# Moving a group's value projections, taps and silu into its own softmax and weight phase

## The chip, the cores and the metric

The kernel runs on all 8 cores of one Trainium2 chip, as one program without exchange between the cores. Core 2b + i computes rows 128 i to 128 i + 127 of the result for batch entry b. The metric is the device time in microseconds of the slowest core.

## The reference, cut to what matters

A decoder block with three sublayers, each followed by a layer norm. The first is a gated slot attention over 256 tokens with 16 heads of width 128, and nearly all of the time goes there:

```python
q = short_conv(h @ Wq, cq); k = short_conv(h @ Wk, ck)      # four taps, then silu
v = short_conv(h @ Wv, cv); w = l2norm(short_conv(h @ Ww, cv))
g = log_sigmoid(h @ Wf1 @ Wf2); beta = sigmoid(h @ Wb)
# per head, step t:
Sk = Sk * exp(g_t) + k_t (x) (beta_t w_t)
Sv = Sv * exp(g_t) + (beta_t w_t) (x) v_t
o_t = softmax(q_t Sk * SCALE) @ Sv
o = o * rsqrt(mean(o*o) + EPS) * norm_w * sigmoid(h @ Wg1 @ Wg2 + bg2);  out = o @ Wo
```

The second sublayer is a mixture by token number (four small gated experts), the third a routed mixture of two out of six experts, whose weights together are the tile that the program calls the mixture weights.

## The kernel before, in words

The 16 heads are worked in G = 4 groups of NS = 4. All tiles of a group are 128 partitions by N = 1024 columns (4 heads by 256 tokens). The recurrence over time is not run step by step: logits and weights are built over LEVELS = 8 levels of a binary tree of time blocks.

A group needs twelve pieces of projection, two halves for each of six kinds: 0 and 1 are the mixing keys w (`T_W`), 2 and 3 the keys, 4 and 5 the queries, 6 and 7 the values (`T_V`), 8 and 9 the decay, 10 and 11 the output gate. `pe_piece` (L531) writes one piece with TensorE into the PSUM bank `J[0]` (even pieces) or `J[1]` (odd pieces). For kinds 0 to 3 ScalarE copies it out with the last of the four taps (`act_tap`, L936), VectorE adds the other three (`dve_taps`, L1176, six instructions of 255, 254 and 253 columns), and ScalarE applies silu (`act_silu`, L944).

Order of the work (each engine's stream is written out by hand; semaphores count, nothing is planned at run time):

- **Setup.** The pieces of group 0 in the order `FIRST`, with the sigmoids, the norm of w and the diagonal logits. It ends with `diagonal(0)` on TensorE, `bw_product` and `first_logits` on VectorE.
- **Level phase of group h.** At each level TensorE forms key-query pairs (L696), transposes (L714) and level logits (L733), GpSimd carries the decays one level on (L1502, L1510) and adds logits (L1533), ScalarE gathers and copies, VectorE masks (L1256) and scales (L1273). Between levels stands one piece of group h + 1, so that group h + 1 is projected a group ahead.
- **Softmax phase.** TensorE transposes the logits (L758), VectorE takes row maxima, ScalarE the exponentials (L1106), TensorE transposes back (L767). Here the last two pieces of group h + 1, its values, are fitted in: piece 6 ahead of the transposes back, piece 7 in four steps between them (`pe_value_step`, L563).
- **Weight phase.** The products of the levels go in the order `W_ORDER` = 3, 2, 5, 4, 6, 1, 7, 8 (k = 1 to 8) through four banks, `WB`. VectorE selects each near level into `ws_t` (L1329, semaphore `wsl`), ScalarE places that into `wd_t` (L1124), copies level 7 (L1127) and the cross weights (L1130). A bank is written again only when its reader is done: the product k waits for `wsl` at 7h + k - 3 for k = 4 to 7. The transposes of the values (`values`, L635) come after k = 5, and ScalarE copies them out (`act_values`, L982). After k = 8 and the norm of the next w (`w_norms`, L608) come the output products (L827, L830), which wait for the copied values, `wd_t` and `wx_t`.
- **Turn to the next group.** ScalarE loads another table and takes logarithm and exponential of the norm of w; VectorE's `bw_product` (L1220) waits for these, and GpSimd's first decays (L1510) wait for `bw_product`.
- **Tail.** After group 3 the last output product with `Wo`, the norms and the two mixtures.

SP issues all loads. The weights of kind `which` for group h + 2 are loaded when the pieces of group h + 1 have read theirs. The mixture weights lie over the projection weights in `wts`, so they are loaded when the last projection is done, in group 2.

Of the kernel before, what the change touches and what calls it, by code (L numbers as in the profile page):

```python
# [31 lines left out]
P = 128  # L32
# [55 lines left out]
CONV_PIECES = 8  # L88
PIECES = 12
ORDER = (0, 1, 2, 3, 4, 5, 8, 9, 10, 11, 6, 7)  # L90
# [49 lines left out]
def build(nc, a):  # L140
# [165 lines left out]
    proj = sem("projected")  # L306
    y0 = sem("first_tap")
# [149 lines left out]
    FIRST_DONE = [max(FIRST.index(2 * k), FIRST.index(2 * k + 1)) + 1 for k in range(6)]  # L457
# [3 lines left out]
    def _(sp):  # L461
# [34 lines left out]
        for which in sorted(range(6), key=lambda k: FIRST_DONE[k]):  # L496
            sp.wait_ge(proj, FIRST_DONE[which])
            load_kind(1, which)
# [4 lines left out]
        def body(h, par, n, last, ahead):  # L503
# [3 lines left out]
            if ahead:  # L507
                for which in sorted(range(6), key=kind_done):
# [16 lines left out]
        sp.dma_start(ctx_sb, a["w_ctx"]).then_inc(d_tail[1], 16)  # L525
        sp.wait_ge(ln_x, LN_BLOCKS)
# [4 lines left out]
    def pe_piece(pe, h, i, bank=None):  # L531
# [4 lines left out]
        elif i < 2:  # L536
            if h > 0:
                pe.wait_ge(cvt, 3 * HP * (CONV_PIECES * h - 1 + i))
            if i == 1 and h > 2:
                pe.wait_ge(wo_a, h - 2)  # L540
        elif i < 6 or h == 0:
            pe.wait_ge(cvt, 3 * HP * (CONV_PIECES * h + i - 1))
        elif i < CONV_PIECES:
            pe.wait_ge(sgd, 4 * h + i - 3)
        elif i < CONV_PIECES + 2:
            pe.wait_ge(cvt, 3 * HP * (CONV_PIECES * h + i - 3))
        else:
            pe.wait_ge(sgd, 4 * h + i - CONV_PIECES - 1)
# [14 lines left out]
    def pe_value_step(pe, h, n):  # L563
        i, which = 2 * T_V + 1, T_V
        if n == 0:
            pe.wait_ge(d_w[which], 16 * (h + 1))
            pe.wait_ge(sgd, 4 * h + i - 3)
        j, c = n // DC, n % DC
        o = which * KIND_COLS + (c * NS + HP + j) * P
        mm = nc.tensor.matmul(J[1][:, j * T:(j + 1) * T], wts[:, o:o + P], x_t[:, c * T:(c + 1) * T],  # L570
                              start=(c == 0), stop=(c == DC - 1))
        if n == HP * DC - 1:
            mm.then_inc(proj, 1)
# [3 lines left out]
    def _(pe):  # L577
# [67 lines left out]
        pe.wait_ge(d_cst, 32)  # L645
        keep_warm(7)
# [28 lines left out]
        def body(h, par, n, last, ahead):  # L675
# [7 lines left out]
            def wo_pieces():  # L683
                if not last:
                    pe.wait_ge(cvt, 3 * HP * CONV_PIECES * (h + 2))
# [75 lines left out]
            piece(2 * T_V)  # L761
# [3 lines left out]
            for i in range(NBLK):  # L765
# [890 lines left out]
```

## Time and profile before

| | |
|---|---|
| median of 3 runs | 301.71 us (300.83 to 301.79) |
| the profiled execution | 301.62 us, span of its slowest core 299.8 us |
| spans of the other cores | 295.6 to 298.1 us |
| busy: TensorE, VectorE, ScalarE, GpSimd | 276.5, 214.6, 198.5, 148.8 us |
| mean granted clock of TensorE | 0.983 |

Busy times are sums over stages with different limits, and a TensorE that is busy is not at its peak. In the 40 equal slices of the span TensorE shows 9 tenths or more in nearly all; VectorE and ScalarE lie between 4 and 9. The cores do the same work and differ by a shift that they have from the setup on. All times below are of core 0, the slowest.

### The profile page before, as it was taken

To read this page: it belongs to the slowest core of one execution; us is meant where nothing else is said; L and a number is where in the kernel's file an instruction comes from. 1 tells how busy PE (TensorE), PEld (TensorE's weight loads), DVE (VectorE), ACT (ScalarE), POOL (GpSimd) and SP (SyncE) were. 2 spreads that over 40 slices of the span, in tenths; PEclk is the share of its full clock that TensorE was granted. 3 is DMA by queue.
4 is the path that set the end of the run, shared out by engine and by line. 5 is a ranking of instruction groups with operands and counts; after the bars stand their busy time and mean duration, and the time that the engine had idled before them with its cause. 6 is when DMAs were issued, how large, how long until landed. Compare 5 with 4: busy or idle time off the path is not lost. (4 is left out here: it accounts for less than half of the span.)

```text
span 299.8 us, 6363 instructions; the slowest of 8 cores (295.6 to 299.8 us)
## 1 busy us (share of the span) xinstructions
PE 276.5 (92%) x2428; PEld 240.9 (80%) x2428; DVE 214.6 (72%) x456; ACT 198.5 (66%) x352; POOL 148.8 (50%) x123
## 2 busy tenths in 40 slices
PE   6999799999999899999999999999987898999593
PEld 5687678998878799978879998888876797878492
DVE  1387579995789999767989996699845655544552
ACT  1278989848879986687987848889863627023160
POOL 0004079931795994339499841595998350000000
PEclk9999999999999999999999999999999799999869
DMA  7967572222203222130030000003840000000000
GB/s 171 313 190 189 142 212 71 72 70 72 72 3 71 72 64 69 45 104 5 2 141 0 2 1 0 4 2 118 233 189 2 0 4 0 0 2 1 0 1 17
DMA packets 6254, 20.45 MB, mean 68 GB/s; under 512 B 832, under 2 KB 1360, under 8 KB 5968
## 3 DMA queue, kind: packets, MB, share of 16 engines
q1 hardware_dynamic: 6224, 20.05, 22.9%
q8 instruction: 19, 0.31, 0.4%
q14 instruction: 11, 0.09, 0.1%
HBM read 19.90 MB, written 0.15 MB: 67 GB/s over the span
## 5 line engine op out<-in xcount | busy, mean ns | idle before, releaser
L1187 DVE SCALAR_TENSOR_TENSOR pre<-j,taps_t,pre 128x255 f32<-128x255 f32 (+2 forms) x192 | 77.5, 472 | 15.7 <-ACT pre L941 15.7
L555 PE MATMUL j<-x_t,wts 128*128 128x256 f32 x232 | 57.3, 392 | 4.7 <-DVE pre L1187 2.9
L555 PEld LDWEIGHTS j<-x_t,wts 128*128 128x128 f32 x232 | 43.6, 196 | 14.4 <-issue 9.0
L1533 POOL TENSOR_TENSOR s_t<-s_t,tm_t 128x512 f32<-128x512 f32 x28 | 36.1, 1291 | 22.5 <-DVE tm_t L1273 22.4
L941 ACT ACTIVATE pre<-j,taps_t 128x256 f32<-128x256 f32 x64 | 26.8, 476 | 13.6 <-PE j L555 13.6
L1552 POOL TENSOR_TENSOR ap_t<-a_t,lev 128x512 f32<-128x512 f32 x16 | 21.1, 1340 | 27.5 <-ACT a_t L1109 27.5
L733 PE MATMUL s<-am_t,rt_t 128*128 128x128 f32 x224 | 29.7, 276 | 0.8 <-DVE am_t L1256 0.4
L1273 DVE TENSOR_TENSOR tm_t<-s,lev 128x512 f32<-128x512 f32 x28 | 19.3, 689 | 13.2 <-PE s L733 13.2
L733 PEld LDWEIGHTS s<-am_t,rt_t 128*128 128x128 f32 x224 | 27.4, 192 | 1.5 <-DVE am_t L1256 1.2
L1569 POOL TENSOR_TENSOR sm<-sm 128x2 f32<-128x2 f32 (+1 forms) x3 | 2.0, 656 | 51.3 <-DVE sm L1392 51.3
L1069 ACT ACTIVATE rt_t<-t 128x512 f32<-128x512 f32 x28 | 16.4, 585 | 15.5 <-PE t L714 15.5
L696 PEld LDWEIGHTS m<-pre,ap_t 128*128 128x128 f32 x192 | 24.6, 191 | 1.7 <-issue 1.0
L696 PE MATMUL m<-pre,ap_t 128*128 128x128 f32 x192 | 25.4, 275 | 0.0
L1510 POOL TENSOR_TENSOR lev<-lev 128x512 f32<-128x512 f32 x20 | 24.8, 1239 | 0.0
L1502 POOL TENSOR_TENSOR lev<-lev 128x512 f32<-128x512 f32 x20 | 22.9, 1144 | 0.0
L1485 POOL TENSOR_TENSOR pre<-pre,beta_b 128x1024 f32<-128x1024 f32 x4 | 11.4, 2845 | 22.8 <-ACT rt_t L965 22.3
L1041 ACT ACTIVATE lev<-lev 128x1024 f32<-128x1024 f32 x20 | 22.4, 1122 | 0.0
L1077 ACT ACTIVATE a_t<-lev 128x512 f32<-128x512 f32 x24 | 15.3, 638 | 6.5 <-POOL lev L1510 5.4
L1256 DVE TENSOR_TENSOR am_t<-m,cst 128x512 f32<-128x512 f32 x24 | 16.4, 683 | 1.8 <-issue 0.9
L992 ACT ACTIVATE ap_t<-pre 128x512 f32<-128x512 f32 x24 | 15.1, 630 | 3.7 <-PE m L696 3.7
L946 ACT ACTIVATE pre<-pre 128x1024 f32<-128x1024 f32 x16 | 16.2, 1054 | 0.1
L1510 POOL TENSOR_TENSOR lev<-bw_t,pre 128x512 f32<-128x512 f32 x4 | 6.1, 1518 | 19.9 <-DVE bw_t L1220 19.9
(207 smaller groups left out, 594.1 us busy)
## 6 DMA issues: line engine op xcount, KB each, us to landing
wts<-in_w_proj SPq DMA_DIRECT2D x16, 512.0 KB, 4.3
wts<-in_w_mix SPq DMA_DIRECT2D x1, 2259.0 KB, 11.7
wts<-in_w_low SPq DMA_DIRECT2D x8, 256.0 KB, 2.7
beta_b<-beta_scratch SPq DMA_DIRECT2D x4, 512.0 KB, 5.1
wo_t<-in_w_o SPq DMA_DIRECT2D x4, 512.0 KB, 8.6
pre<-in_w_ctx SPq DMA_DIRECT2D x1, 1024.0 KB, 9.8
cst<-in_consts SPq DMA_DIRECT2D x1, 608.0 KB, 10.3
lev<-in_w_setup SPq DMA_DIRECT2D x1, 272.0 KB, 6.3
```

The costliest lines, as they stand in the source:

```text
L555: mm = nc.tensor.matmul(out, wts[:, o:o + P], x_t[:, c * T:(c + 1) * T], start=(c == 0), stop=(c == DC - 1))
L696: mm = nc.tensor.matmul(out[:, b * P:(b + 1) * P], left_stationary(keys, kl_t, b, l), right_of_batch(queries, b, l), start=True, stop=True)
L733: mm = nc.tensor.matmul(out[:, b * P:(b + 1) * P], buf(rt_t, l)[:, b * P:(b + 1) * P], buf(am_t, l)[:, b * P:(b + 1) * P], start=True, sto ...
L941: nc.scalar.activation(pt(par, which)[:, s * T:(s + 1) * T], J[i % 2][:, j * T:(j + 1) * T], ACT.Copy, scale=tap_col(h, s, which, TAPS - 1 ...
L1041: nc.scalar.activation(kept_pair(l, u), kept_pair(l - 1, u), ACT.Copy).then_inc(kpt, 1)
L1069: nc.scalar.activation(buf(rt_t, l), TP[l % 2][:, :], ACT.Copy).then_inc(rts, 1)
L1187: nc.vector.scalar_tensor_tensor(y[:, n:T], J[i % 2][:, j * T:(j + 1) * T - n], tap_col(h, s, which, TAPS - 1 - n), y[:, n:T], ALU.mult, A ...
L1273: nc.vector.tensor_tensor(compact(buf(tm_t, l), l), compact(SP_[l % 2][:, :], l), decay, ALU.mult).then_inc(sms, 1)
L1502: nc.gpsimd.tensor_tensor(halves(p_of(par, l), u)[:, :, 1, :], hp[:, :, 1, :], hp[:, :, 0, u - 1:u].to_broadcast([P, N // (2 * u), u]), AL ...
L1510: nc.gpsimd.tensor_tensor(halves(q_of(par, l), u)[:, :, 0, :], halves(qv, u)[:, :, 0, :], hp[:, :, 1, u - 1:u].to_broadcast([P, N // (2 * ...
L1533: nc.gpsimd.tensor_tensor(dst, dst, src, ALU.add).then_inc(sas, 1)
L1552: nc.gpsimd.tensor_tensor(compact(ap_t[:, k % APS * HALF:(k % APS + 1) * HALF], l), right(a_t[:, :], l), p_right(par, l), ALU.mult).then_i ...
```

## The change

The values of a group are no longer projected a group ahead but in the softmax phase of the group itself. The setup loses pieces 6 and 7 (`FIRST`), and so does every group's order (`PIECES` 12 to 10). `pe_value_step` now makes both halves, at the two places at which the values of group h + 1 stood, and in group 3 too, where nothing stood. The first tap of half 0 goes to VectorE (`dve_value_first`), that of half 1 stays on ScalarE (`act_value_tap`); VectorE's taps are split: half 0's first pair after the row maxima, its second pair among the scaled probabilities, and the last eight instructions between the second and the third selection. The silu of the values comes after those of w, keys and queries, and the transposes of the values after k = 7 instead of k = 5. VectorE copies level 7 in ScalarE's place. The mixture weights are loaded when the copy of level 7 of the last group is done, and the weights of the values of group h + 1 when the values of group h are projected. Two warming matmuls of group 3 go.

```diff
@@ ORDER and FIRST
-ORDER = (0, 1, 2, 3, 4, 5, 8, 9, 10, 11, 6, 7)
+ORDER = (0, 1, 2, 3, 4, 5, 8, 9, 10, 11)
...
-    FIRST = [0, 1, 2, 3, 8, 4, 9, 5, 10, 11, 6, 7]
+    FIRST = [0, 1, 2, 3, 8, 4, 9, 5, 10, 11]
...
@@ SP
+            if not last:
+                sp.wait_ge(vpd, 2 * h + 2)
+                load_kind(h + 1, T_V)
...
-                sp.wait_ge(o_d, 2 * (G - 1))
-                sp.dma_start(wts[:, 0:X_COLS], a["w_mix"]).then_inc(d_tail[2], 16)
...
+        sp.wait_ge(vpd, 2 * G)
+        sp.wait_ge(w7s, G)
+        sp.dma_start(wts[:, 0:X_COLS], a["w_mix"]).then_inc(d_tail[2], 16)
@@ TensorE
+        pe.wait_ge(sgd, 2)
         keep_warm(7)
         diagonal(0)
...
-            piece(2 * T_V)
+            for n in range(HP * DC):
+                pe_value_step(pe, h, 0, n)
...
-                if i in VALUE_STEPS and not last:
-                    pe_value_step(pe, h + 1, VALUE_STEPS.index(i))
+                if i in VALUE_STEPS:
+                    pe_value_step(pe, h, 1, VALUE_STEPS.index(i))
...
-            if last:
-                keep_warm(2, out=WB[0])
...
-                if k == 5:
+                if k == 7:
                     values(h, par)
@@ ScalarE
-        first_tap(6)
         nc.scalar.preload_act_table_set("silu_and_others")
         act_silu(act, 0, 0, T_Q)
...
-        first_tap(7)
...
+            act_value_tap(act, h, par)
             nc.scalar.preload_act_table_set("silu_and_others")
             if not last:
                 act_silu(act, h + 1, nxt, T_W)
-                act_tap(act, h + 1, nxt, 2 * T_V, ORDER.index(2 * T_V))
-            act_silu(act, h, par, T_V)
-            if not last:
                 act_silu(act, h + 1, nxt, T_K)
                 act_silu(act, h + 1, nxt, T_Q)
-                act_tap(act, h + 1, nxt, 2 * T_V + 1, ORDER.index(2 * T_V + 1))
+            act_silu(act, h, par, T_V)
             act_values(act, h)
...
-            act.wait_ge(w_d, 9 * h + 8)
-            nc.scalar.activation(wd_t[0:P // 2, :].rearrange("p (i t) -> p i t", t=P)[:, :, P // 2:P],
-                                 WB[7][0:P // 2, :].rearrange("p (i t) -> p i t", t=P // 2), ACT.Copy).then_inc(w7s, 1)
@@ VectorE
+            dve_value_first(dve, h, par)
+            dve_value_taps(dve, h, par, 0, (1,))
             dve.wait_ge(at_d, 2 * h + 1)
             nc.vector.tensor_copy(a_t[:, 0:HC], MP[0][:, :]).then_inc(ats[0], 1)
             scaled_probs(AP_VECTOR[0], 0)
+            dve_value_taps(dve, h, par, 0, (2,))
...
-                if k == 3 and not last:
-                    dve_taps(dve, h + 1, nxt, 2 * T_V)
+                if k == 2:
+                    dve_value_taps(dve, h, par, 0, (3,))
+                    dve_value_taps(dve, h, par, 1, range(1, TAPS))
+            dve.wait_ge(w_d, 9 * h + 8)
+            nc.vector.tensor_copy(wd_t[0:P // 2, :].rearrange("p (i t) -> p i t", t=P)[:, :, P // 2:P],
+                                  WB[7][0:P // 2, :].rearrange("p (i t) -> p i t", t=P // 2)).then_inc(w7s, 1)
             if not last:
                 qk_product(h + 1, nxt)
-                dve_taps(dve, h + 1, nxt, 2 * T_V + 1)
                 qk1_product(h + 1, nxt)
```

Line numbers shift by up to some 40 in the changed program. The first place is the end of the setup on ScalarE: the gate's sigmoids, then before the change the first tap of piece 6 (L941), the table load, the silu of the queries and the table load for the logarithms. Before:

```order
L959 ACTIVATE pre<-s,taps_t 128x256 [waits projected]
L959 ACTIVATE pre<-s,taps_t 128x256
L941 ACTIVATE pre<-j,taps_t 128x256 [waits projected]
L941 ACTIVATE pre<-j,taps_t 128x256
L1021 ACT_TABLE_LOAD
L946 ACTIVATE pre<-pre 128x1024 [waits taps_added]
L1023 ACT_TABLE_LOAD
L971 ACTIVATE rt_t<-m,sm 128x512 [waits w_norm_summed]
```

The same place in the changed program:

```order
L982 ACTIVATE pre<-s,taps_t 128x256 [waits projected]
L982 ACTIVATE pre<-s,taps_t 128x256
L1043 ACT_TABLE_LOAD
L969 ACTIVATE pre<-pre 128x1024 [waits taps_added]
L1045 ACT_TABLE_LOAD
L994 ACTIVATE rt_t<-m,sm 128x512 [waits w_norm_summed]
```

The pair of first taps, and the wait for piece 6 with it, is gone from ahead of the table load.

The second place is VectorE in the weight phase, from the second selection on (L1329 before, L1367 now; the shape tells the level: 128x128x2 is k = 2, 128x16x16 k = 3). Before:

```order
L1329 COPY_PREDICATED ws_t<-msk,t 128x128x2 [waits level_weights,near_weights_selected]
L1329 COPY_PREDICATED ws_t<-msk,t 128x16x16 [waits level_weights,near_weights_selected]
L1187 SCALAR_TENSOR_TENSOR pre<-j,taps_t,pre 128x255 [waits first_tap] x2
L1187 SCALAR_TENSOR_TENSOR pre<-j,taps_t,pre 128x254 [waits taps_added] x2
L1187 SCALAR_TENSOR_TENSOR pre<-j,taps_t,pre 128x253 [waits taps_added] x2
L1329 COPY_PREDICATED ws_t<-msk,s 128x32x8 [waits level_weights,near_weights_selected]
L1329 COPY_PREDICATED ws_t<-msk,s 128x8x32 [waits level_weights,near_weights_selected]
L1329 COPY_PREDICATED ws_t<-msk,t 128x256 [waits level_weights,near_weights_selected]
L1209 TENSOR_TENSOR tm_t<-pre 128x1024 [waits silu_done]
```

The same place in the changed program:

```order
L1367 COPY_PREDICATED ws_t<-msk,t 128x128x2 [waits level_weights,near_weights_selected]
L1208 SCALAR_TENSOR_TENSOR pre<-j,taps_t,pre 128x253 [waits value_taps_added] x2
L1208 SCALAR_TENSOR_TENSOR pre<-j,taps_t,pre 128x255 [waits value_first_tap_by_scalar] x2
L1208 SCALAR_TENSOR_TENSOR pre<-j,taps_t,pre 128x254 [waits value_taps_added] x2
L1208 SCALAR_TENSOR_TENSOR pre<-j,taps_t,pre 128x253 [waits value_taps_added] x2
L1367 COPY_PREDICATED ws_t<-msk,t 128x16x16 [waits level_weights,near_weights_selected]
L1367 COPY_PREDICATED ws_t<-msk,s 128x32x8 [waits level_weights,near_weights_selected]
L1367 COPY_PREDICATED ws_t<-msk,s 128x8x32 [waits level_weights,near_weights_selected]
L1367 COPY_PREDICATED ws_t<-msk,t 128x256 [waits level_weights,near_weights_selected]
L1373 COPY wd_t<-t 64x8x64 [waits level_weights]
L1245 TENSOR_TENSOR tm_t<-pre 128x1024 [waits silu_done]
```

Eight taps now stand ahead of the third selection, where six stood behind it, and the copy of level 7 follows the last selection.

The third place is TensorE in the weight phase, from the product k = 5 on (`s<-ap_t` with 64x32; k = 6 is `t<-ap_t,bw_t`, k = 7 the one with 64x64, k = 8 the one with 128x128; L635 and L648 are the transposes of the values). Before:

```order
L781 MATMUL s<-ap_t,lev 64x32 [waits near_weights_selected,probs_scaled_by_vector]
L635 MATMUL m<-cst,pre 128x128 [waits probs_scaled_by_vector,value_silu_done]
L635 MATMUL m<-cst,pre 128x128 x7
L781 MATMUL t<-ap_t,bw_t 64x32 [waits near_weights_selected,probs_scaled]
L808 MATMUL t<-ap_t,lev 64x64 [waits near_weights_selected,probs_scaled]
L812 MATMUL s<-ap_t,lev 128x128 [waits near_weights_selected,probs_scaled]
L608 MATMUL s<-rt_t,ones_f 128x512 [waits near_weights_selected,w_squared]
```

The same place in the changed program:

```order
L794 MATMUL s<-ap_t,lev 64x32 [waits near_weights_selected,probs_scaled_by_vector]
L794 MATMUL t<-ap_t,bw_t 64x32 [waits near_weights_selected,probs_scaled]
L821 MATMUL t<-ap_t,lev 64x64 [waits near_weights_selected,probs_scaled]
L648 MATMUL m<-cst,pre 128x128 [waits probs_scaled_by_vector,value_silu_done]
L648 MATMUL m<-cst,pre 128x128 x7
L825 MATMUL s<-ap_t,lev 128x128 [waits near_weights_selected,probs_scaled]
L621 MATMUL s<-rt_t,ones_f 128x512 [waits near_weights_selected,w_squared]
```

The transposes of the values moved behind the products k = 6 and k = 7.

## Rows read from the trace of the kernel before

**Rows 1.** Page, part 1: busy time, share of the span and instructions of TensorE.

```profile
PE 276.5 (92%) x2428; PEld 240.9 (80%) x2428; DVE 214.6 (72%) x456; ACT 198.5 (66%) x352; POOL 148.8 (50%) x123
```

**Rows 2.** Timeline, ScalarE, end of setup: start, duration, work [idle before <- releaser].

```profile
30.76 0.84 ACT L941 ACTIVATE pre<-j,taps_t 128x256 f32<-128x256 f32 x2 [0.47 <-PE j L555]
31.62 1.28 ACT L1021 ACT_TABLE_LOAD   x1
```

**Rows 3.** Timeline, TensorE, end of setup and third level of group 0.

```profile
28.83 3.62 PE L555 MATMUL j<-x_t,wts 128*128 128x256 f32 x16
34.21 1.97 PE L555 MATMUL j<-x_t,wts 128*128 128x256 f32 x8 [1.76 <-DVE pre L1187]
...
52.14 1.97 PE L555 MATMUL j<-x_t,wts 128*128 128x256 f32 x8 [0.17 <-DVE pre L1187]
```

**Rows 4.** Timeline, VectorE and GpSimd, end of setup.

```profile
37.69 1.22 DVE L1220 TENSOR_TENSOR bw_t<-pre,rt_t 128x1024 f32<-128x1024 f32 x1 [1.79 <-ACT rt_t L976]
...
38.99 1.53 POOL L1510 TENSOR_TENSOR lev<-bw_t,pre 128x512 f32<-128x512 f32 x1 [9.04 <-DVE bw_t L1220]
```

**Rows 5.** Timeline, VectorE, softmax and weight phase of group 2.

```profile
188.88 0.69 DVE L1309 COPY a_t<-m 128x512 f32<-128x512 f32 x1 [2.26 <-PE m L767]
...
193.59 0.76 DVE L1329 COPY_PREDICATED ws_t<-msk,t 128x256 f32<-128x256 uint8 x1 [0.38 <-PE t L781]
194.52 0.46 DVE L1329 COPY_PREDICATED ws_t<-msk,t 128x256 f32<-128x256 uint8 x1 [0.18 <-PE t L781]
194.87 2.41 DVE L1187 SCALAR_TENSOR_TENSOR pre<-j,taps_t,pre 128x255 f32<-128x255 f32 x6
...
205.37 1.22 DVE L1220 TENSOR_TENSOR bw_t<-pre,rt_t 128x1024 f32<-128x1024 f32 x1
```

**Rows 6.** Timeline, TensorE, softmax and weight phase of group 2.

```profile
184.29 1.04 PE L758 MATMUL t<-cst,s_t 128*128 128x128 f32 x8
...
196.21 1.09 PE L635 MATMUL m<-cst,pre 128*128 128x128 f32 x8
197.24 1.13 PE L781 MATMUL t<-ap_t,bw_t 128*64 128x32 f32 x32
198.19 1.12 PE L808 MATMUL t<-ap_t,lev 128*64 128x64 f32 x16
```

**Rows 7.** Timeline, ScalarE, weight phase of group 2 and turn to group 3.

```profile
197.34 1.09 ACT L982 ACTIVATE vc_t<-m 128x512 f32<-128x512 f32 x2 [0.33 <-PE m L635]
199.25 1.28 ACT L1124 ACTIVATE wd_t<-ws_t 64x512 f32<-64x512 f32 x2 [0.82 <-DVE ws_t L1329]
...
201.05 0.58 ACT L1130 ACTIVATE wx_t<-s 128x512 f32<-128x512 f32 x1
...
204.10 1.15 ACT L976 ACTIVATE rt_t<-rt_t 128x512 f32<-128x512 f32 x2
```

**Rows 8.** Timeline: weight phase of group 0, then turn from group 1 to 2.

```profile
80.17 0.75 DVE L1329 COPY_PREDICATED ws_t<-msk,t 128x256 f32<-128x256 uint8 x1 [0.33 <-PE t L781]
83.21 1.09 PE L635 MATMUL m<-cst,pre 128*128 128x128 f32 x8
...
147.07 1.15 ACT L976 ACTIVATE rt_t<-rt_t 128x512 f32<-128x512 f32 x2
149.09 1.22 DVE L1220 TENSOR_TENSOR bw_t<-pre,rt_t 128x1024 f32<-128x1024 f32 x1
```

**Rows 9.** Timeline, TensorE, softmax and weight phase of group 3.

```profile
232.08 1.06 PE L758 MATMUL t<-cst,s_t 128*128 128x128 f32 x8 [1.71 <-DVE s_t L1298]
...
248.87 0.68 PE L827 MATMUL m<-vc_t,wd_t 128*128 128x128 f32 x4 [1.36 <-ACT wx_t L1130]
```

**Rows 10.** Windows, group 3: length, busy of PE, PEld, DVE, ACT, POOL, clock, DMA.

```profile
236.00:238.00 2.00, 2.00 (x22) 1.77 (x23) 1.36 (x5) 1.57 (x2) 0.85 (x1) 0.50 0.00 0
```

**Rows 11.** DMA issue of the mixture weights (KB, us to landing), their first reader.

```profile
wts<-in_w_mix SPq DMA_DIRECT2D x1, 2259.0 KB, 11.7
263.30 0.15 DVE L1417 CAST sm<-wts 128x1 uint32<-128x1 f32 x1
```

More of the change, by code:

```diff
@@ L87 @@
 TAP_OF = {T_W: 2, T_K: 0, T_Q: 1, T_V: 2}
[L88 to L90 removed]
+CONV_PIECES = 6
+PIECES = 10
+ORDER = (0, 1, 2, 3, 4, 5, 8, 9, 10, 11)
 def kind_done(which):
@@ L451, in build @@
     block = block.__enter__()
-    FIRST = [0, 1, 2, 3, 8, 4, 9, 5, 10, 11, 6, 7]
+    FIRST = [0, 1, 2, 3, 8, 4, 9, 5, 10, 11]
+    STEADY = (T_W, T_K, T_Q, T_G, T_S)
     FIRST_BANK = {8: TP[0], 9: TP[1], 10: SP_[0], 11: SP_[1]}
     which_of = lambda i: i // 2
-    FIRST_DONE = [max(FIRST.index(2 * k), FIRST.index(2 * k + 1)) + 1 for k in range(6)]
+    FIRST_DONE = {k: max(FIRST.index(2 * k), FIRST.index(2 * k + 1)) + 1 for k in STEADY}
     @block.sync
@@ L495, in _ @@
         load_beta(0)
-        for which in sorted(range(6), key=lambda k: FIRST_DONE[k]):
+        for which in sorted(STEADY, key=lambda k: FIRST_DONE[k]):
             sp.wait_ge(proj, FIRST_DONE[which])
@@ L507, in body @@
             if ahead:
-                for which in sorted(range(6), key=kind_done):
+                for which in sorted(STEADY, key=kind_done):
                     sp.wait_ge(proj, PIECES * (h + 1) + kind_done(which))
                     load_kind(h + 2, which)
+            if not last:
+                sp.wait_ge(vpd, 2 * h + 2)
+                load_kind(h + 1, T_V)
             if h == G - 2:
@@ L1017, in _ @@
         first_tap(5)
-        for i in range(CONV_PIECES, PIECES):
+        for i in range(8, 12):
             first_sigmoid(i)
-        first_tap(6)
         nc.scalar.preload_act_table_set("silu_and_others")
@@ L1098, in body @@
                 nc.scalar.preload_act_table_set("sigmoid_and_others")
-                for i in range(CONV_PIECES, PIECES):
+                for i in range(8, 12):
                     act_sigmoid(act, h + 1, nxt, i, ORDER.index(i))
@@ L1173, in _, with dve_value_first, dve_value_taps @@
                                  ACT.Gelu, bias=b1_sb[0:fn, ch:ch + 1]).then_inc(fge, 1)
+    def dve_value_first(dve, h, par):
+        dve.wait_ge(vpd, 2 * h + 1)
+        for j in range(HP):
+            nc.vector.tensor_scalar(pt(par, T_V)[:, j * T:(j + 1) * T], J[0][:, j * T:(j + 1) * T],
+                                    tap_col(h, j, T_V, TAPS - 1), None, ALU.mult).then_inc(vfd, 1)
+    def dve_value_taps(dve, h, par, half, taps):
+        done = 3 * HP * (2 * h + half)
+        for n in taps:
+            for j in range(HP):
+                s = half * HP + j
+                y = pt(par, T_V)[:, s * T:(s + 1) * T]
+                if n == 1:
+                    dve.wait_ge(vfa if half else vfd, HP * (h + 1))
+                else:
+                    dve.wait_ge(vct, done + HP * (n - 2) + j + 1)
+                nc.vector.scalar_tensor_tensor(y[:, n:T], J[half][:, j * T:(j + 1) * T - n],
+                                               tap_col(h, s, T_V, TAPS - 1 - n), y[:, n:T],
+                                               ALU.mult, ALU.add).then_inc(vct, 1)
     def dve_taps(dve, h, par, i, taps=range(1, TAPS)):
@@ L1227, in first_logits @@
                                         bw_t[:, half * HC:(half + 1) * HC], ALU.mult).then_inc(s0s, 1)
-        for i in range(2 * T_Q, 2 * T_V + 1):
+        for i in range(2 * T_Q, 2 * T_Q + 2):
             dve_taps(dve, 0, 0, i)
```

50 lines of the change are left out of this document (33 added, 17 removed).

## The prediction

> **What bounds the kernel now.** I read the busy shares first. TensorE is busy for 92% of the span [rows 1], so the first thought is that only its work counts, and the change moves its work without making less of it. The next view, the timeline of each engine stage by stage, corrects that: at the seams TensorE is held by others. At the end of the setup it finishes pieces 6 and 7 at about 32.4 us, sits 1.76 us until VectorE has added the taps of piece 6, and at 52.14 it waits for taps again [rows 3]. Both rows show the same thing: from there on a chain over the other engines sets the pace. `bw_product` waits 1.79 us for ScalarE's exponentials, and GpSimd's first decay waits for `bw_product` [rows 4]. At the turn between groups it is the same chain: in group 2 ScalarE's exponentials end at 204.10 + 1.15 = 205.25 [rows 7] and VectorE's `bw_product` starts at 205.37 [rows 5], so the two are even. In group 1 VectorE is the later one: 149.09 against 148.22 [rows 8]. In group 3 TensorE waits 1.71 us for the last logits and 1.36 us for the cross copy of ScalarE [rows 9]. So the kernel has to be costed seam by seam, not by TensorE's sum.
>
> **Setup.** The change takes `first_tap(6)` and its wait from ScalarE. Today ScalarE is idle for 0.47 us, from 30.29 on, and works until the table load at 31.62 [rows 2]. Without that the load starts at 30.29: 1.33 us sooner. Everything behind it is in one chain (silu of the queries, table, logarithms, exponentials, `bw_product`, GpSimd, gathers, taps), so all of it moves by the same amount. TensorE loses the whole of 28.83 to 34.21 [rows 3], 5.4 us, but can't use it, since it meets that chain again at 52.14 at the latest. VectorE's six taps of piece 7 and ScalarE's pair for it go as well; they stood in slots that nobody waited for. On SP's queue one load less stands ahead of the residual's, on which VectorE waits there, so that wait doesn't grow. I take **-1.35 us**; the bounds are -0.5 (if something hidden sits under the chain) and -5.4.
>
> **Softmax phase.** VectorE has 2.26 us of idle time before its copy of the probabilities [rows 5]. The new first taps and the first pair of taps are four instructions; at the pace of the taps, (2.41 - 0.1)/6 = 0.385 us each [rows 5], they need 1.6 us from the moment half 0 is projected, and fit, barely. The second pair, 0.8 us, goes into the 0.4 us in which VectorE waits for ScalarE and into VectorE's slack ahead of the second selection, which waits 0.38 us for TensorE [rows 5]. TensorE does the same work at the same places as before in groups 0 to 2. I cost this phase at nothing there; without the cover it would be 0.4 us in each group.
>
> **Weight phase, groups 0 to 2.** Two things change on the path.
> First, the transposes of the values start after k = 6 and k = 7, which are 0.95 and 1.06 us long [rows 6]: 2.0 us later. From the start of the transposes ScalarE then needs 1.13 us until it can copy, and 1.09 + 1.28 + 0.58 us and the hand-overs for values, placing and cross weights [rows 7]: 4.1 us, without the idle 0.82 and without the copy of level 7, which leaves it. Today the cross copy ends at 201.63, 5.4 us after the transposes start. That makes 2.0 + 4.1 - 5.4 = **+0.7 us**, even if nobody waits.
> Second, k = 7 writes the bank that the third selection reads (it waits for `wsl` at 7h + 4), and the third selection now stands behind eight taps. In group 2 the second selection starts at 193.59; the taps follow 0.65 us later and take 8 x 0.385 = 3.1, the third selection 0.46 [rows 5]: with the signal, k = 7 may start at 197.85. TensorE, with k = 6 in the place of the transposes, gets there at 196.21 + 0.95 = 197.16 [rows 6]: a wait of **0.7 us**. In group 0 the same sum gives 80.17 + 4.26 = 84.43 against 83.21 + 0.95 = 84.16 [rows 8]: 0.27 us. Behind the waiting k = 7 stand the transposes, and behind them ScalarE's copies, the exponentials and `bw_product`.
> Group 2: 0.7 + 0.7 = +1.4. Group 0: 0.7 + 0.27, about +0.95. In group 1 the chain has 0.87 us of room, since VectorE loses six taps ahead of `bw_product`; only TensorE's output products move, by less than 0.7: I take +0.5, between 0 and +1.4. The sum for the three is **+2.85**, between 0 and +4.2 (three times group 2's).
>
> **Group 3.** Here the values are new work for TensorE, two pieces with no counterpart. In group 2 the second selection starts 193.59 - 184.29 = 9.30 us after the transposes of the logits [rows 5, 6]; in group 3 that is 241.38, and a little sooner, as ScalarE has no sigmoids ahead of its exponentials: 241.1. From there: 4.26 to k = 7, 1.06 for it, 4.1 for the copies, 0.1 for the signal: output products at 250.65 against 248.87 [rows 9]. **+1.8 us**; the bounds are +0.4 (the filler alone, if the block of taps is hidden) and +3.
>
> **Loads.** The mixture weights are issued after VectorE's copy of level 7 of group 3. By the sum above k = 7 ends at 246.4; a copy of 512 columns from PSUM takes 0.69 us [rows 5], the load 11.7 [rows 11]: about 258.9. Their first reader is at 263.30 today [rows 11] and later then. Cost nothing; a transfer twice as long would block VectorE. The weights of the values have a whole group's time.
>
> **Sum:** 301.62 - 1.35 + 2.85 + 1.8 = 304.9 us. The profiled execution, 301.62, is 0.09 below the median, so no correction. A difference of 0.3%, 0.9 us, is about what a measurement of this kernel can tell from none.
>
> **Rivals.**
> *The block is hidden.* If the eight taps and the later transposes end inside ScalarE's idle time (0.33 and 0.82 us [rows 7]), nothing is left but the setup and the filler of group 3: 301.62 - 1.35 + 0.6 = 300.9. For it: the margins are tenths of a microsecond. Against it: the idle 0.82 is counted already, and eight taps are 0.8 us longer than six and stand ahead of the third selection.
> *TensorE sets the setup.* At the end of the setup 5.4 us of its time go [rows 3]; if ScalarE's chain weren't there, the gain would be 5.4 instead of 1.35 and the time 304.9 - 4.05 = 300.85, not slower; it decides from a gain of 3.8 us on. Against it: the 1.79 us that `bw_product` waits [rows 4]. The Trainium skill (Perfetto Trace Analysis, Optimization Strategies) asks to keep the matmul engine as busy as possible, and by that rule the change is good, since it fills TensorE's gaps in group 3; the trace bears it out in the middle of the groups, not at the seams.
> *The clock falls in group 3.* Today TensorE is granted half its clock, 1.2 GHz, in 236 to 238 [rows 10], after an idle 1.71 us and a stretch paced by ScalarE [rows 9]. In the changed kernel the values fill that stretch, so I expect full clock there; but TensorE then waits about 1 us before k = 7 and 2 us before the output products. If the clock falls there, two to three microseconds of dense work go at half speed: +1.3, 306.2. The Trainium skill (TensorE: Matmul & The Clock Gate, HAM oscillation) tells of kernels in which repeated waits of the array bring back the lower clock; it speaks against the change, and 306.2 would be the time by it.
>
> **How the numbers follow.** Forecast 0.59, hidden block 0.13, TensorE in the setup 0.07, clock 0.18; 0.03 for the rest (a late load, up to +5). The predicted time is the forecast's, 304.9; its own range, with the waits at 0 to 0.7 in each group and the setup at up to -2.5, is 302.6 to 306.2. Leaving out most of the two rivals below it, the range is 301.9 to 306.9. Faster: half of each of the two lower rivals, 0.10. Same: the other half and a little of the forecast, 0.14. Slower: 0.76.
>
> **What would show it.** Right: on ScalarE the table load at the end of the setup directly behind the sigmoids, and `bw_product` of group 0 near 36.3; on TensorE an idle time of 0.3 to 0.8 us before k = 7 that a selection ends; cross copies that end about 4.1 us after the transposes start; output products of group 3 waiting over 1.5 us for ScalarE; full clock in the softmax phase of group 3. Wrong: no wait before k = 7, or a turn between groups that doesn't grow, or a setup shorter by over 2.5 us. Each of these can be read by itself.

## The result and the profile after

The changed kernel took 305.84 and 305.94 us; two more executions, in which a pair of cores ran at a mean clock of 0.90 and took some 320 us, are left out, as are such executions of every run below, and such cores of a profile. The kernel before has a median of 301.75 there. The ratio is **1.0166, 95% interval 1.0119 to 1.0213**: slower by 3.6 to 6.4 us. The forecast's 304.9, against the 301.71 that it was made from, is a ratio of 1.0106, just under that interval; the clock rival's 306.2 is 1.0149, inside it.

The first view is the list of cores of the changed kernel: span and mean granted clock of TensorE.

```profile
core 0: 300.6 us, clock 0.988
core 1: 300.9 us, clock 0.988
core 2: 299.1 us, clock 0.987
core 3: 301.2 us, clock 0.982
core 4: 300.7 us, clock 0.988
core 5: 303.8 us, clock 0.982
core 6: 302.9 us, clock 0.976
core 7: 300.6 us, clock 0.988
```

The metric is the slowest core, and that is now core 5; before it was core 0, with 299.8. Cores 5 and 6 stand out, and their clocks are among the three lowest (core 3's is as low, at no cost). So the comparison has to be made by stage and by core. The table gives the time between two events that every core has: ScalarE's first sigmoid of the setup, TensorE's first transpose of the logits of each group (T0 to T3), its first output product of group 3 (O3), and the end. All are starts read from the timeline, the end is the span; medians of the eight cores, with the extremes where they matter.

| stretch, us | before | after | difference | forecast |
|---|---|---|---|---|
| sigmoids to T0 | 42.27 (42.26 to 42.29) | 40.94 (40.92 to 40.95) | -1.33 | -1.35 |
| T0 to T1 | 55.09 (55.07 to 55.49) | 56.30 (56.29 to 56.31) | +1.21 | +0.95 |
| T1 to T2 | 57.61 (57.56 to 58.17) | 57.99 (57.98 to 58.00) | +0.38 | +0.5 |
| T2 to T3 | 47.62 (47.59 to 47.79) | 48.90 (48.79 to 48.94) | +1.28 | +1.4 |
| T3 to O3 | 16.50 (16.36 to 16.79) | 18.47 (18.46 to 18.49) | +1.97 | +1.8 |
| O3 to the end | 50.7 (50.7 to 50.9) | 50.7; cores 5 and 6: 52.3, 52.2 | 0; +1.6 on two | 0 |

On the typical core the sum is +3.5 us, and the forecast said +3.3. Beyond that there is the last line: two cores lose 1.6 us, and one of them is the slowest.

**Setup.** ScalarE on core 5, answering [rows 2]: start, duration, work.

```profile
28.96 1.57 ACT L982 ACTIVATE pre<-s,taps_t 128x256 f32<-128x256 f32 x4
30.55 1.28 ACT L1043 ACT_TABLE_LOAD   x1
```

The table load stands directly behind the sigmoids; the pair of taps and its wait are gone. `bw_product` starts 7.66 us after the sigmoids, in place of 8.97.

**Weight phase of group 2**, core 5: TensorE, then VectorE, then ScalarE, answering [rows 5 to 7].

```profile
184.19 1.04 PE L772 MATMUL t<-cst,s_t 128*128 128x128 f32 x8
...
197.58 1.12 PE L821 MATMUL t<-ap_t,lev 128*64 128x64 f32 x16 [0.58 <-DVE ws_t L1367]
198.62 1.09 PE L648 MATMUL m<-cst,pre 128*128 128x128 f32 x8
...
202.76 0.68 PE L840 MATMUL m<-vc_t,wd_t 128*128 128x128 f32 x4 [0.44 <-ACT wx_t L1146]
```

```profile
193.36 0.75 DVE L1367 COPY_PREDICATED ws_t<-msk,t 128x256 f32<-128x256 uint8 x1
193.90 3.18 DVE L1208 SCALAR_TENSOR_TENSOR pre<-j,taps_t,pre 128x253 f32<-128x253 f32 x8
197.01 0.42 DVE L1367 COPY_PREDICATED ws_t<-msk,t 128x256 f32<-128x256 uint8 x1
...
206.34 1.22 DVE L1256 TENSOR_TENSOR bw_t<-pre,rt_t 128x1024 f32<-128x1024 f32 x1 [2.71 <-ACT rt_t L999]
```

```profile
197.12 1.06 ACT L969 ACTIVATE pre<-pre 128x1024 f32<-128x1024 f32 x1 [2.00 <-DVE pre L1208]
...
202.02 0.60 ACT L1146 ACTIVATE wx_t<-s 128x512 f32<-128x512 f32 x1
```

TensorE waits 0.58 us for the third selection before k = 7, at 4.22 us after the second selection (the forecast: 4.26). The cross copy ends at 202.62, 4.0 us after the transposes of the values start (4.1). `bw_product`, which was even with ScalarE in this group, now waits 2.71 us for it: ScalarE's chain sets the turn. And there is a line that the forecast does not have: the silu of the values runs from 197.12 to 198.18, between the taps and the transposes. It ends 0.44 us ahead of them, so here k = 7 still holds them.

**Group 3**, TensorE on core 5, answering [rows 9].

```profile
233.02 1.06 PE L772 MATMUL t<-cst,s_t 128*128 128x128 f32 x8 [1.70 <-DVE s_t L1333]
...
246.31 1.12 PE L821 MATMUL t<-ap_t,lev 128*64 128x64 f32 x16 [0.79 <-DVE ws_t L1367]
247.36 1.09 PE L648 MATMUL m<-cst,pre 128*128 128x128 f32 x8
...
251.50 0.68 PE L840 MATMUL m<-vc_t,wd_t 128*128 128x128 f32 x4 [2.15 <-ACT wx_t L1146]
```

Windows of core 5, then of core 0, answering [rows 10] (busy time of PE, PEld, DVE, ACT, POOL; granted clock; DMA share; GB/s):

```profile
250.00:254.00 4.00, 2.50 (x14) 2.54 (x15) 0.80 (x2) 2.76 (x5) 0.00 (x0) 0.77 0.87 276
254.00:258.00 4.00, 4.00 (x22) 3.77 (x21) 1.54 (x3) 1.36 (x4) 0.00 (x0) 0.80 0.73 302
```

```profile
250.00:254.00 4.00, 4.00 (x31) 3.85 (x32) 1.22 (x2) 2.24 (x3) 0.00 (x0) 1.00 1.05 397
254.00:258.00 4.00, 3.42 (x20) 2.89 (x19) 2.80 (x6) 1.70 (x3) 0.00 (x0) 1.00 0.06 18
```

The half clock of [rows 10] in the softmax phase is gone: core 5 has 1.00 in 234 to 238. On core 5 it falls later, in the output products behind the two waits; on core 0, with the same waits, it does not. The load of the mixture weights (DMA share) runs beside it on both.

### The profile page after: what moved, and what is told of

It is laid out like the page before. It is cut to its first block and busy times, and to the rows that moved or that the text cites. A ratio compares the mean times of both kernels' runs of the same rounds, so it can differ in the third digit from the quotient of the medians.

```text
span 303.8 us, 6357 instructions; the slowest of 8 cores (299.1 to 303.8 us)
## 1 busy us (share of the span) xinstructions
PE 275.9 (91%) x2424; PEld 240.2 (79%) x2424; DVE 218.9 (72%) x468; ACT 193.4 (64%) x340; POOL 152.0 (50%) x123
## 5 line engine op out<-in xcount | busy, mean ns | idle before, releaser
L1223 DVE SCALAR_TENSOR_TENSOR pre<-j,taps_t,pre 128x255 f32<-128x255 f32 (+1 forms) x144 | 58.1, 472 | 14.0 <-ACT pre L954 14.0
L564 PE MATMUL j<-x_t,wts 128*128 128x256 f32 x192 | 47.9, 394 | 3.7 <-DMA wts<-in_w_proj 1.9
L564 PEld LDWEIGHTS j<-x_t,wts 128*128 128x128 f32 x192 | 36.4, 197 | 12.2 <-issue 7.7
L954 ACT ACTIVATE pre<-j,taps_t 128x256 f32<-128x256 f32 x48 | 20.0, 473 | 13.9 <-PE j L564 13.9
L1526 POOL TENSOR_TENSOR pre<-pre,beta_b 128x1024 f32<-128x1024 f32 x4 | 15.7, 3936 | 24.1 <-DMA beta_b<-beta_scratch 23.7
L1208 DVE SCALAR_TENSOR_TENSOR pre<-j,taps_t,pre 128x255 f32<-128x255 f32 (+2 forms) x48 | 19.7, 474 | 0.1
L583 PE MATMUL j<-x_t,wts 128*128 128x256 f32 x64 | 17.3, 383 | 0.0
```

What stands on the lines that cost most here:

```text
L564: mm = nc.tensor.matmul(out, wts[:, o:o + P], x_t[:, c * T:(c + 1) * T], start=(c == 0), stop=(c == DC - 1))
L583: mm = nc.tensor.matmul(J[half][:, j * T:(j + 1) * T], wts[:, o:o + P], x_t[:, c * T:(c + 1) * T], start=(c == 0), stop=(c == DC - 1))
L954: nc.scalar.activation(pt(par, which)[:, s * T:(s + 1) * T], J[i % 2][:, j * T:(j + 1) * T], ACT.Copy, scale=tap_col(h, s, which, TAPS - 1 ...
L1208: nc.vector.scalar_tensor_tensor(y[:, n:T], J[half][:, j * T:(j + 1) * T - n], tap_col(h, s, T_V, TAPS - 1 - n), y[:, n:T], ALU.mult, ALU. ...
L1223: nc.vector.scalar_tensor_tensor(y[:, n:T], J[i % 2][:, j * T:(j + 1) * T - n], tap_col(h, s, which, TAPS - 1 - n), y[:, n:T], ALU.mult, A ...
```

## The experiments

Theory A is the forecast's: the wait before k = 7 is on the path with its whole length, as the transposes stand behind it. Theory B came with the silu's line: VectorE's eight taps and ScalarE's silu set the transposes of the values, and k = 7's wait lies beside them.

**Taps behind the third selection.**

```diff
-                if k == 2:
+                if k == 3:
                     dve_value_taps(dve, h, par, 0, (3,))
                     dve_value_taps(dve, h, par, 1, range(1, TAPS))
```

> The changed kernel with the block of eight value taps behind the third selection of the weight phase instead of ahead of it, so that k = 7 finds its bank free. Theory A (the forecast's own): the wait before k = 7 (0.59 us in group 0, 0.79 us in group 3 on core 5) is on the path. Without it the output products start 0.6 to 0.8 us sooner in each group, counted from the group's transposes of the logits: from 18.57 to about 17.9 us, in group 3 from 18.47 to 17.7; in all 2 to 2.7 us less. Theory B: VectorE's taps and the silu behind them set the transposes of the values, and the wait before k = 7 only fills time that would be spent waiting for the silu. Then the wait before k = 7 goes, the third selection's 0.43 us moves ahead of the taps, the silu ends 0.43 us later, a wait of the transposes for ScalarE takes its place, and the lengths stay within 0.15 us; the time stays within 0.5 us.

On core 1, group 0, VectorE and then TensorE:

```profile
75.64 0.76 DVE L1367 COPY_PREDICATED ws_t<-msk,t 128x256 f32<-128x256 uint8 x1
76.58 0.46 DVE L1367 COPY_PREDICATED ws_t<-msk,t 128x256 f32<-128x256 uint8 x1 [0.17 <-PE t L794]
76.92 3.19 DVE L1208 SCALAR_TENSOR_TENSOR pre<-j,taps_t,pre 128x253 f32<-128x253 f32 x8
```

```profile
79.07 1.12 PE L821 MATMUL t<-ap_t,lev 128*64 128x64 f32 x16
81.26 1.09 PE L648 MATMUL m<-cst,pre 128*128 128x128 f32 x8 [1.06 <-ACT pre L969]
```

The wait before k = 7 is gone, and TensorE waits 1.06 us for ScalarE's silu in its place. From the transposes of the logits to the output products it takes 18.92 us in place of 18.57, in group 3 18.67 in place of 18.47. The run is read by these lengths alone; it has no time to set beside the others. Theory A falls. B named the new wait, but missed the size, a loss of 0.35 (0.2 in group 3) where it had 0 to 0.15. The third selection has to wait 0.17 us for TensorE itself, so the taps start 1.28 us after the second selection, not 0.54: 0.74 later, and the silu with them. Of that, 0.44 falls into the time in which k = 7 used to hold the transposes (group 2 of the changed kernel: the silu ends at 198.18, they start at 198.62); the rest, 0.3 and the silu's signal, is the loss. So in the changed kernel k = 7 holds the transposes by 0.44 us less the signal, not by the 0.6 that it waits; the silu stands right behind.

**The same with the silu in halves.**

```diff
-        nc.scalar.activation(pt(par, which), pt(par, which), ACT.Silu).then_inc(vsl if which == T_V else sil, 1)
+            for half in range(2):
+                act.wait_ge(vct, 3 * HP * (2 * h + half + 1))
+                y = pt(par, which)[:, half * HC:(half + 1) * HC]
+                nc.scalar.activation(y, y, ACT.Silu).then_inc(vsl, 1)
...
```

On TensorE, the first four transposes of the values then wait for the first half alone.

> The run with the taps behind the third selection, and beside that the silu of the values in two halves, the first half as soon as its own taps are added. Theory B (VectorE's taps and the silu behind them set the transposes of the values): the last silu takes about 0.55 in place of 1.06 us, so TensorE's wait for it (1.06 us in group 0 of that run) falls to about 0.5, and the output products start 0.5 us sooner, 18.4 us after the transposes of the logits in place of 18.92, in group 3 18.15 in place of 18.67. If something else on TensorE sets them, they stay at 18.9.

Core 1, group 0, TensorE and ScalarE:

```profile
82.58 1.12 PE L822 MATMUL t<-ap_t,lev 128*64 128x64 f32 x16
83.63 1.37 PE L649 MATMUL m<-cst,pre 128*128 128x128 f32 x8
```

```profile
83.66 0.63 ACT L972 ACTIVATE pre<-pre 128x512 f32<-128x512 f32 x1 [1.71 <-DVE pre L1213]
```

From the transposes of the logits to the output products it takes 18.07 us in place of 18.92, in group 3 17.82: less by 0.85 us, more than the 0.5 expected; the rows show why: the transposes of the first half run while the second silu does. It is 0.5 to 0.65 under the changed kernel. B holds: with k = 7 out of the way, what ends last is the taps and the silu. Moving the block and cutting the silu are one mend; the first alone makes it worse, and the second alone was not run. Its time was 302.5 and 302.66 beside 299.46 to 301.64 of the kernel before.

This run also tells something of the clock. TensorE has no wait before k = 7 or before the transposes of the values, and still three cores take 52.3 to 52.6 us from O3 to the end. Core 3, TensorE and windows:

```profile
246.53 0.68 PE L841 MATMUL m<-vc_t,wd_t 128*128 128x128 f32 x4 [2.15 <-ACT wx_t L1151]
```

```profile
246.00:250.00 4.00, 3.47 (x22) 3.50 (x23) 1.29 (x3) 2.26 (x3) 0.00 (x0) 0.74 0.89 380
```

So the wait before the output products is enough for a fall; the one before k = 7 is not needed.

**Level 7 back on ScalarE.**

```diff
+            act.wait_ge(w_d, 9 * h + 8)
+            nc.scalar.activation(wd_t[0:P // 2, :].rearrange("p (i t) -> p i t", t=P)[:, :, P // 2:P],
...
-            nc.vector.tensor_copy(wd_t[0:P // 2, :].rearrange("p (i t) -> p i t", t=P)[:, :, P // 2:P],
...
```

> The changed kernel with the copy of level 7 back on ScalarE, ahead of the cross copy. If ScalarE's chain sets the output products in every group, they start 0.58 us later in each (the length of that copy), counted from the transposes of the logits: 18.57 to 19.15, in group 3 18.47 to 19.05; the time grows by 1.7 to 2.3 us, to about 308. If VectorE's bw_product sets the turn of the groups, the output products still move by 0.58 but the length from one group's transposes to the next one's stays or falls, since VectorE is free of a copy of 0.70 us; then only group 3's 0.58 shows in the time.

```profile
88.25 0.59 ACT L1146 ACTIVATE wd_t<-t 64x512 f32<-64x512 f32 x1
88.74 0.58 ACT L1149 ACTIVATE wx_t<-s 128x512 f32<-128x512 f32 x1
```

Above, ScalarE on core 1: the copy costs 88.74 - 88.25 = 0.49. The output products come 0.48 later in every group (19.05, in group 3 18.95), and every length between groups grows by 0.46 to 0.49: ScalarE's chain is the path, and this part of the change helps the new order. Its time was 306.77 and 306.78, where about 308 was expected; the lengths grew by 1.9 us in all, but no core on which the clock falls started as late as core 5 of the changed kernel. A side result: the wait before the output products of group 3 is 2.62 us in place of 2.15, and now six cores of eight take 52.3 to 52.6 from there to the end.

**Level 7 on VectorE in the kernel before** (the same move, there).

> The kernel before with only one part of the change: VectorE copies level 7. By the forecast's sum ScalarE's chain after the transposes of the values shrinks by 0.58 us in every group: output products from 17.54 to about 17.0 us after the transposes of the logits in groups 0 and 2, and from 16.5 to 15.9 in group 3. In group 1 VectorE is the later one and has 0.7 us more to do: 0 to +0.7 there. In all -0.9 to -1.7: 300.0 to 300.8. Rival: VectorE, which has six value taps of the next group in that phase, is late with the copy and with bw_product, and the turn grows by up to 0.7 us in each of three groups: up to 303.5.

In group 2 nothing on any core, and nothing in group 0 on the quietest: 17.54, as before. There TensorE goes from the norms to the output products without a wait, so ScalarE's copy was not on their path, and `bw_product` then hangs on VectorE. In group 3, where TensorE waits for ScalarE, it was worth 0.55: 15.72 on the two cores at full clock, against 16.28 for the kernel with fillers, below. The other six cores took 16.13 to 17.32 there, so the typical core gained nothing. On four cores T0 to T1 took 56.8, 1.7 more (last section). It took 303.14 and 303.56 beside 300.44 to 304.2 of the kernel before: no gain.

**Fillers in group 3, too many.** A filler is a product of constants on TensorE that nobody reads.

```diff
+                if k == 7 and last:
+                    pe.wait_ge(apv, vector_products(h, 8))
+                    keep_warm(6, out=MP[0])
...
+            else:
+                keep_warm(16, out=WB[0])
+
             pe.wait_ge(vcs, 2 * h + 2)
```

> The changed kernel with six filler matmuls of TensorE ahead of the wait before k = 7 and sixteen ahead of the wait before the output products, in group 3 alone. Theory clock: TensorE's idle 0.8 and 2.1 us there make the granted clock fall on some cores (on cores 5 and 6 the stretch from the first output product of group 3 to the end took 52.3 and 52.2 us, on the other six 50.66 to 50.73), and the slowest core sets the time. With the gaps filled all eight cores take about 50.7 us for that stretch and the kernel's time falls by about 1.6 us, to 304.3. Rival: the clock falls for another reason (the load of the mixture weights beside it, the core's own budget); then two or three cores of a run still show 52.2 and the time stays at 305.9.

TensorE on core 0:

```profile
242.66 1.60 PE L594 MATMUL m<-cst 128*128 128x128 f32 x12
...
247.09 3.74 PE L594 MATMUL s<-cst 128*128 128x128 f32 x32
```

One filler is two matmuls here, 0.23 to 0.27 us; they stand in the way for 2 us (T3 to O3: 20.44). From there to the end five cores take 49.3, two 50.6 and core 5 51.8. In the output products the clock is 1.00 on all eight; core 5 loses its time near the end, where its clock is 0.50 for longer. The time was 306.5 and 306.8: the clock speaks for the idle time as the cause, the time cannot, as the fillers cost more than they give.

**Fillers that fit**: three and eight at the same places, then eleven more ahead of the token sums.

> The changed kernel with fillers that fit its gaps in group 3: one filler took 0.25 us in the run with six and sixteen of them (3.74 us for sixteen), so now three ahead of the wait before k = 7 (0.75 us in a wait of 0.79) and eight ahead of the wait before the output products (1.9 us in a wait of 2.0 to 2.15). Theory clock (the rival of the forecast): the idle time is what makes the clock fall on some cores; the output products start 18.5 us after the transposes of the logits on every core, as in the changed kernel, and from there to the end every core takes 50.7 or less, none 52.2. The slowest core then takes 1.6 us less, 304.3 in all. If the clock falls for another reason, two or more cores keep 52.2.

> The same with eleven more fillers (2.7 us) in TensorE's idle 2.95 us ahead of the token sums near the end, behind which the granted clock is 0.50 for some 6 us on every core (284 to 290 on core 0). If that idle time makes the clock fall, the stretch from group 3's first output product to the end shrinks from 50.7 to about 49.3 on all cores, and the kernel takes about 303; if not, it stays at 50.7.

Windows of core 5 with three and eight:

```profile
250.00:254.00 4.00, 3.63 (x32) 3.47 (x32) 1.07 (x2) 3.48 (x5) 0.00 (x0) 1.00 0.86 258
254.00:258.00 4.00, 4.00 (x23) 3.55 (x22) 2.75 (x5) 2.25 (x5) 0.00 (x0) 1.00 0.76 321
```

Full clock beside the same load; T3 to O3 18.51; from O3 to the end no core over 50.72 and four at 49.4, where the clock falls for a shorter time near the end. The ratio to the kernel before is 1.0096 (1.0064 to 1.0128), about 2 us better than the change alone. Not all of that is the output products: the slowest core of the profiled execution is one of the four that gain 1.3 us near the end. That the idle time makes the clock fall there is shown by the clock itself. In the four profiled runs of the new order without fillers (the changed kernel, taps behind the third selection, the same with the silu in halves, level 7 on ScalarE) it falls in the output products on 12 of 28 cores, on at least one in each run; in the four with fillers on none of 30. With eleven more, seven cores take 47.9 from O3 to the end and one 49.4: ratio 1.0057 (1.0020 to 1.0095). That gain of nearly 3 us has nothing to do with the change, as the next run shows.

**The kernel before with fillers** (six ahead of group 3's transposes of the logits, four among those of the probabilities, eleven ahead of the token sums near the end).

> The kernel before with fillers in the two places where its clock is granted at half: six ahead of group 3's transposes of the logits (idle 1.71 us) and four among the transposes of the probabilities, and eleven ahead of the token sums near the end (idle 2.95 us). If idle time makes the clock fall, the granted clock is 1.0 in 234 to 238 and in 284 to 290, the output products of group 3 come 15.7 to 15.9 us after the transposes of the logits in place of 16.5, and from there to the end it takes about 49.3 in place of 50.7: the kernel takes about 299.5. If the fillers stand in the way of the transposes, group 3's length grows by up to 1 us instead.

Windows of core 2:

```profile
234.00:238.00 4.00, 3.03 (x35) 2.68 (x37) 2.45 (x7) 3.36 (x10) 0.46 (x1) 1.00 0.02 4
284.00:292.00 8.00, 8.00 (x51) 6.69 (x49) 4.21 (x21) 4.11 (x11) 0.00 (x0) 1.00 0.01 3
```

Full clock in both places. T3 to O3 is 16.28, only 0.2 under 16.50, where 0.6 to 0.8 was expected: the half clock of [rows 10] cost little; TensorE still waits 1.36 us for ScalarE's cross copy there. From O3 to the end it takes 47.9 to 48.05 on five cores and 49.4 on three. Ratio 0.9956 (0.9929 to 0.9984).

**The setup alone**, in the kernel before: VectorE does the first tap of piece 6.

```diff
-        first_tap(6)
...
+        for j in range(HP):
+            nc.vector.tensor_scalar(pt(0, T_V)[:, j * T:(j + 1) * T], J[0][:, j * T:(j + 1) * T],
+                                    tap_col(0, j, T_V, TAPS - 1), None, ALU.mult).then_inc(yv, 1)
...
```

> The kernel before with the setup's part alone, reached in another way: the first tap of piece 6 in the setup goes from ScalarE to VectorE, which is idle there for 2.74 us. Forecast's chain (ScalarE's silu, table, logarithms, exponentials, bw_product): the table load comes 1.3 us sooner and bw_product too, and group 0's transposes of the logits move from 69.85 (median of the cores) to about 68.5, the same as in the changed kernel. Rival, TensorE sets the end of the setup: it still has the pieces 6 and 7 to do and meets the fillers and the diagonal sums at the same time as before (34.8 on core 4), so first_logits at 38.3 and all behind it stay, and the gain is under 0.5.

VectorE on core 4:

```profile
35.49 1.23 DVE L1223 TENSOR_TENSOR bw_t<-pre,rt_t 128x1024 f32<-128x1024 f32 x1 [0.67 <-ACT rt_t L978]
38.52 1.29 DVE L1229 TENSOR_TENSOR s_t<-s,bw_t 128x512 f32<-128x512 f32 x2 [1.80 <-PE s L609]
```

From the sigmoids to `bw_product` it takes 7.66 us on every core, as in the changed kernel, in place of 8.97: the chain's 1.3. But the first logits then wait 1.80 us for TensorE, which still has its pieces, and from the sigmoids to T0 it takes 41.61 (one core 41.95): half of the gain arrives, more than the under 0.5 of the rival and half of what the forecast's chain alone would give. The ratio is 0.9992 (0.9964 to 1.0019), no difference. So the forecast's 1.33 needed both parts: the tap off ScalarE, and the pieces off TensorE.

**The setup and the fillers together**, in the kernel before.

> The kernel before with the first tap of piece 6 on VectorE and the fillers in group 3's softmax and near the end together. The parts alone gave a ratio of 0.9992 (setup 0.66 us shorter from its sigmoids to group 0's transposes of the logits, 41.6 in place of 42.27) and 0.9956. If they add up: 41.6, output products of group 3 at 16.3, 47.9 from there to the end, a ratio of 0.993 to 0.995, about 1.8 us under the kernel before. If the setup's gain is taken back later, 0.9956 again.

They add up: 41.61, 16.28, 47.9 (four cores) to 49.4. **Ratio 0.9928 (0.9896 to 0.9959): 0.4 to 1.0% faster than the kernel before**, and so faster than the changed one.

**All mends on the changed kernel.**

> The changed kernel with all that the runs showed to help it: taps behind the third selection, silu of the values in halves, the fitting fillers in group 3 and near the end. Adding up the lengths: 18.07 in groups 0 to 2 (0.5 us less than in the changed kernel), 17.85 in group 3 (0.6 less), 47.9 from there to the end. Against the changed kernel with fillers alone (ratio 1.0057) that is 2.1 us less: a ratio of 0.997 to 1.001, level with the kernel before. If the better turn makes the fillers too long for their gaps, group 3 keeps 18.3.

The same length is 18.06 to 18.23 in groups 0 to 2, nearly as expected, but group 3 keeps 18.51, the second case: the fillers are now too long for the shorter gaps. The transposes of the values start 14.38 us after those of the logits there, and 13.39 in the run without fillers. Ratio 1.0026 (1.0001 to 1.0051), a little above the 0.997 to 1.001 expected. Nearly all of the loss can be mended in the new order, but the old one gains from fillers too (0.9956) and stays ahead.

## Why the prediction was right, and where it was wrong

The setup was right in size, to 0.02 us, and the chain on ScalarE is there as described; the rival in which TensorE sets it by 5.4 is out. But the sentence that TensorE loses 5.4 us and "can't use it" is wrong: with the tap alone moved, half of the gain arrives, 0.66 of 1.33, and the first logits wait for TensorE.

The softmax phase cost nothing in groups 0 to 2, as said: from the transposes of the logits to k = 0, the first product of the weight phase, 6.07 us in both kernels on nearly every core.

In the weight phases the sum was right on the median core, 2.87 against 2.85, and 2.1 on core 0, from whose rows it was made. That is luck in part. Group 0 was taken for 0.95 and cost 1.21: its wait before k = 7 was read as 0.27 from core 0, where the transposes start 12.21 us after those of the logits, against 11.79 on most cores, and it measured 0.59; group 2 was taken for 1.4 and cost 1.28. And a step under the sum was wrong: "Second, k = 7 ... a wait of 0.7 us", as a price. The wait is there with its length and its releaser, and yet it is not worth that length: had k = 7 not waited, the transposes would have waited for the silu, at most 0.44 us sooner. The forecast followed the taps to the third selection and to TensorE, and left out the instruction that the taps feed, ScalarE's silu of 1.06 us. Both routes end within 0.44 us of each other, and so the sum came out all the same: by luck. The rival "the block is hidden" is out with it: the block holds the transposes by the third selection and, right behind, by the silu.

Group 3 was mis-sized little: +1.97 on the median core, +1.69 on core 0, against +1.8. (Without the block the prediction prices it once at +0.4 and once at +0.6; nothing hung on that.)

The step that missed the time is the clock, and the way it was asked. It was costed well (+1.3; measured 1.6 on two cores), but it got one chance, 0.18, as though the kernel were one core. It happens or not on each of eight cores, and the slowest is the metric: two cores of eight in the profiled execution; in the other one, which has no trace, the three longest cores, 304.0, 303.5 and 302.9, have clocks of 0.982, 0.976 and 0.976 and the other five, at 0.987 to 0.988, are at 300.5 or less. With the fillers that fit, without these falls but with the gain near the end on some cores, the ratio is 1.0096, and the forecast's 1.0106 lies in that interval. The rule weighed there, of the Trainium skill (TensorE: Matmul & The Clock Gate, HAM oscillation), that waits bring the array back to the lower clock, agrees in its direction with the falls behind the wait of 2.15 us on core 5; the same wait on core 0 left the clock at 1.00. What decides between such cores stays open; with a wait of 2.62 it was six of eight.

For the slowest cores the account closes as well: core 5's sigmoids start at 28.96, core 0's of before at 28.71. With that 0.25, -1.34, +0.81, +0.19, +1.04, +1.69 and +1.39 (core 5's stretches less core 0's, in the order of the table) make 4.0 = 303.8 - 299.8. So on core 0, from which the forecast was made, the stretches give +2.4 and not +3.3; that the time came out above 304.9, and not below, is the fall of the clock on the core that also started last.

## What to carry to other kernels

A wait that the trace shows, even one that was foreseen to a tenth, is worth its length only if nothing else ends just behind it: follow every output of the block that causes it, not only the one that the waiting engine reads. On a kernel whose time is its slowest core, ask of an event that comes per core how likely it is that any core has it. And fill an engine's idle time only with as much as fits: with the right number of fillers the time fell by 2 us, with twice that number the output products came 2 us later.

## What the runs showed of the hardware

VectorE's product of two 128x1024 operands in SBUF took 1.2 to 3.38 us, by its place beside GpSimd's multiplication by the betas. In group 1 of the kernel before (core 4), VectorE and GpSimd:

```profile
140.22 3.13 DVE L1209 TENSOR_TENSOR tm_t<-pre 128x1024 f32<-128x1024 f32 x1
...
139.91 2.36 POOL L1485 TENSOR_TENSOR pre<-pre,beta_b 128x1024 f32<-128x1024 f32 x1
```

and in group 1 of the changed kernel (core 4):

```profile
139.37 0.70 DVE L1373 COPY wd_t<-t 64x512 f32<-64x512 f32 x1
140.00 1.20 DVE L1245 TENSOR_TENSOR tm_t<-pre 128x1024 f32<-128x1024 f32 x1
...
139.57 4.45 POOL L1526 TENSOR_TENSOR pre<-pre,beta_b 128x1024 f32<-128x1024 f32 x1
```

One of the two pays, in every group of every run here. In the first, VectorE's product ends at 143.35, 1.1 us after GpSimd's, about its own length; in the second GpSimd takes the extra 2.1. The Trainium skill (SBUF — State Buffer, Summary: rules for kernel authors) says that of a VectorE instruction with two SBUF inputs and a GpSimd instruction that reads SBUF, the later one blocks until the first is done. The first pair agrees. In the second GpSimd's row starts 0.43 us ahead of VectorE's product, and yet GpSimd pays. What tells the loser there is the order with VectorE's copy of level 7, directly ahead of the product. In all eight profiled runs with that copy on VectorE, on every core, GpSimd starts before the product; it pays where it starts after the copy (by 0.03 to 0.24 us), and VectorE pays where GpSimd starts ahead of the copy (by 0.01 to 1.25). Why the copy decides stays open. In the kernel before, VectorE lost in group 1 on all eight cores (2.50 to 3.19), in the changed kernel in no group on any core (1.19 to 1.20). So VectorE's lateness in group 1, from which the forecast took 0.87 us of room, was for the greater part this: there the product is 1.8 us longer than in groups 0 and 2 and starts 0.7 later after the transposes of the logits (core 4). In variants of the kernel before it struck some cores in group 0 too: with level 7 on VectorE the four cores with 1.82 to 2.83 us there are the four whose T0 to T1 is 1.7 us longer. That it costs time depends on slack: with the taps behind the third selection the product also takes 2.75, and `bw_product` still waits 1.31 us for ScalarE.
